# Attention of a one-core transformer block: written out batch by batch, value products lagging across groups, next heads loaded in portions

**Profile.** How to read it: one execution, slowest core, us unless ns; L and a number is a source line. 1 busy time by engine, 2 the same in 40 slices (tenths; PEclk the granted TensorE clock), 3 DMA queues, 4 the chain that set the end, 5 groups by cost and what they waited for, 6 DMA issues and landing times. The chain is left out here.

```text
span 1581.0 us, 29127 instructions
## 1 busy us (share of the span) xinstructions
PE 1410.5 (89%) x9874; PEld 871.5 (55%) x9874; DVE 1071.8 (68%) x1963; ACT 798.6 (51%) x1038; POOL 477.8 (30%) x451
## 2 busy tenths in 40 slices
PE   2879995999999799998999999999998997999964
PEld 1457774888888655444445444445444443444243
DVE  7498884444444397887676887877887787788134
ACT  1235443444444304675564675664765665666731
POOL 3734443111111167997998300000000000000013
PEclk9689996999999855999796999996998998999988
DMA  8889996222228158119118008007017026001035
GB/s 284 294 294 335 337 324 233 94 93 93 93 93 133 56 157 139 52 55 144 56 53 149 28 9 115 15 17 115 9 28 108 9 32 106 10 9 44 16 100 201
DMA packets 120213, 179.19 MB, mean 113 GB/s; under 512 B 12369, under 2 KB 77650, under 8 KB 116754
## 3 DMA queue, kind: packets, MB, share of 16 engines
q1 hardware_dynamic: 112402, 156.52, 37.8%
q0 software_dynamic: 7680, 20.98, 5.0%
HBM read 96.98 MB, written 75.76 MB: 109 GB/s over the span
## 5 line engine op out<-in xcount | busy, mean ns | idle before, releaser
L1362 DVE TENSOR_REDUCE tops<-p_m 128x1 f32<-128x512 f32 (+3 forms) x1280 | 699.7, 604 | 174.7 <-PE p_m L1439 85.2
L1327 ACT ACTIVATE probs<-p_s 128x1024 f32<-128x1024 f32 (+3 forms) x640 | 549.7, 896 | 389.9 <-PE p_s L1428 210.3
L1439 PE MATMUL p_m<-ks,qs 48*128 48x512 f32 (+3 forms) x1280 | 529.2, 481 | 55.6 <-DMA qs<-top_part 19.1
L1439 PEld LDWEIGHTS p_m<-ks,qs 48*128 48x128 f32 x1280 | 252.1, 208 | 363.3 <-DVE tops L1362 281.3
L1450 PE MATMUL p_s<-qs,ks 50*128 50x512 f32 (+3 forms) x1280 | 433.7, 451 | 4.1 <-ACT probs L1327 2.7
L1488 PE MATMUL p_y<-probs,vs 128*32 128x512 f32 (+3 forms) x2560 | 319.9, 579 | 0.0
L1450 PEld LDWEIGHTS p_s<-qs,ks 50*128 50x128 f32 x1280 | 222.1, 204 | 32.7 <-ACT probs L1327 26.9
L1635 POOL TENSOR_TENSOR mix<-mix,x_kept 128x1024 f32<-128x1024 f32 x8 | 18.8, 2351 | 673.2 <-DVE mix L1628 673.2
L1428 PE MATMUL p_m<-hide_q,pick_row 64*128 64x128 bf16 x1024 | 154.3, 240 | 0.0
L1428 PE MATMUL p_s<-hide_k,pick_row 64*128 64x128 bf16 x1024 | 139.3, 234 | 0.0
L941 DVE TENSOR_TENSOR hid_e<-p_eu,gelu_e 128x512 f32<-128x512 f32 x64 | 44.3, 692 | 119.7 <-ACT gelu_e L897 119.6
(11 more groups left out here) (209 smaller groups left out, 1948.1 us busy)
## 6 DMA issues: line engine op xcount, KB each, us to landing
xb<-zeros SPq DMA_DIRECT2D x8, 1024.0 KB, 6.1
qkh<-q_high SPq DMA_DIRECT2D x32, 256.0 KB
qkl<-q_low SPq DMA_DIRECT2D x32, 256.0 KB
v<-v_out SPq DMA_DIRECT2D x8, 1024.0 KB, 6.4
rows<-xb SPq DMA_DIRECT2D x8, 1024.0 KB, 7.4
ob<-e_out SPq DMA_DIRECT2D x8, 1024.0 KB, 5.6
qs<-qkh SPq DMA_DIRECT2D x32, 256.0 KB
ks<-qkh SPq DMA_DIRECT2D x32, 256.0 KB
```

The source lines that it names most:

```text
L1327: s_.activation(probs[s % 3][:, 2 * r:2 * r + 2, 0:w], p_s[r][:, :, 0:w], ACT.Exp).then_inc(p_ready, 1)
L1362: v.tensor_reduce(tops[j % 2][:, h % 2 * HP + h // 2, t % TC, c:c + 1], p_m[unit[0] % MB][:, 0:w], AX.X, ALU.max).then_inc(max_read, 1)
L1439: mm = t_.matmul(out[:, 0:w], qs[bb][rows, p, t * P:(t + 1) * P], ks[bb][rows, p, c * CH:c * CH + w], start=True, stop=c != j)
```

**Timings so far.**

- median of 3 runs (lowest, highest): 1575.78 us (1566.72, 1576.12)
- profiled execution, its own time: 1582.78 us
- its span, first to last instruction: 1581.0 us
- mean granted TensorE clock: 0.898 of full

**Task.**

```python
xn = _layernorm(x, axis=-1)
# attention
q, k, v = (xn @ Wq.T + bq, xn @ Wk.T + bk, xn @ Wv.T + bv)      # split in 16 heads of 16
q, k = apply_rope(q), apply_rope(k)
att = where(tril, q @ k.T / sqrt(16), -inf)                     # 2048 x 2048 for each head
s = (softmax(att) @ v) @ Wo.T + bo
# experts
g = silu(combined_or_fallback(xn))
out = x + s * g
```

**Patch.**

1. The hardware loop over groups is gone in `attend`: all engines have the eight groups as straight-line code, with constants in the waits.
2. The groups go batch by batch: four of batch 0, then four of batch 1. Buffers `qs`, `ks`, `vs` are chosen by the group's parity.
3. The value products lag two steps throughout: those of a group's two last steps stand after the first two steps' scores of the next group. `probs` has 4 buffers in place of 3, and ACT waits for the product 3 steps back, not 2.
4. LAG is 22 in place of 20, so each `turn` comes two steps earlier: chunks 2, 3, 0, 1 after steps 2, 18, 22, 30.
5. SP issues the 12 pieces of the next heads in three portions of four: at the group's start (once the scores of the group before are made), after `tops_in` of chunk 2, and, with the values, after `y_out` of chunk 0. The store of the former group's last chunk stands behind the first portion.
6. Sums and reciprocals: batch 0's 16 heads in group 4, batch 1's first 12 in group 7, each head its own DMA in and out; the reciprocals are placed after step 11 as before. Batch 1's last four heads stay in `finish`.
7. x isn't kept. GpSimd fetches each of its 32 tiles with one more DMA (128 KB), and `finish` loads it again in 8 DMAs of 512 KB: four after the last sums' store, four in its loop.

```diff
 def heads_piece(sp, a, into, sem, hg, b, n):
+    w, rest = divmod(n, 2 * KP)
+    part, e = divmod(rest, 2)
...
+    sp.dma_start(into[w][first:first + HD].bitcast(F32), src[e]).then_inc(sem, 16)
...
-        LAG = 20
+        LAG = 22
+        GROUPS = [(b, hg) for b in range(B) for hg in range(NG)]
+        ALL = len(GROUPS) * S
+        DEEP = 4
...
+            for g in range(len(GROUPS)):
+                follows = g + 1 < len(GROUPS)
                 if follows:
-                    sp.wait_ge(rows_set, 4)
-                    sp.wait_ge(pv_done, count(i, b, S, 0, CREDIT))
-                    load(i, b, 1 - b)
-                if last:
-                    (sums_in_early, sums_in_late)[b]()
-                tops_in(b, 2, count(i, b, UNITS, group_turn[2], HEAD_UNITS))
-                y_out(i, b, 0)
-                y_out(i, b, 1)
...
+                    sp.wait_ge(rows_set, 4)
+                    if g:
+                        sp.wait_ge(s_made, 2 * S * g)
+                    heads(g + 1, 0, 4)
+                if g:
+                    y_out(g - 1, 3)
+                tops_in(g, 2)
+                if follows:
+                    heads(g + 1, 4, 8)
+                y_out(g, 0)
+                if follows:
+                    heads(g + 1, 8, PIECES)
+                    if g:
+                        sp.wait_ge(pv_done, S * g)
+                    load_values(g + 1)
+                for b in range(B):
+                    if g == B * NG // 2 * (b + 1) - b:
+                        all_stored(g - 1)
+                        for hg in range(NG - b):
+                            sums_in(sp, a, sums[b][hg * HG * C:(hg + 1) * HG * C], hg, b, C, sums_loaded[b])
+                y_out(g, 1)
+                tops_in(g, 3)
+                if follows:
+                    tops_in(g + 1, 0)
+                y_out(g, 2)
...
+                nc.gpsimd.dma_start(x_in[t % 2][:], xs[t]).then_inc(x_came[t % 2], 16)
...
+            for gs in range(ALL):
+                if gs >= 3 and (gs - 3) % S in ENDS:
+                    keep_y(gs - 3)
+                _, j, k = at_step(gs)
+                w = CH - P * max(k - TC * j, 0)
+                if gs >= DEEP:
+                    act.wait_ge(pv_done, gs - DEEP + 1)
...
+                for b in range(B):
+                    if n == (B * NG // 2 * (b + 1) - b) * S + LAG + ENDS[1]:
+                        dve.wait_ge(sums_loaded[b], 16 * (H - HG * b))
+                        v.reciprocal(inverse[b][:], sums[b][:]).then_inc(inv_ready, 1)
...
+            for gs in range(ALL):
+                n = gs + LAG
+                g, j, k = at_step(gs)
+                if n < ALL and n % S == 0:
+                    pe.wait_ge(in_loaded[n // S % 2], 16 * PIECES * (n // S // 2 + 1))
+                if k == 0:
+                    pe.wait_ge(top_stored[j], TOPS * (g + 1))
+                for r in range(2):
+                    pair(gs, n, r)
+                if gs % S == 2:
+                    pe.wait_ge(v_loaded[g % 2], 16 * (g // 2 + 1))
+                if gs >= 2:
+                    values(gs - 2)
+                if turn_after(n):
+                    turn(n)
+            values(ALL - 2)
+            values(ALL - 1)
...
 # finish
+            inv_out(sp, a, late[1], NG - 1, B - 1, P // HG, inv_stored)
+            for s in range(RING):
+                x_back(s)
...
                 sp.wait_ge(summed, s + 1)
+                if s + RING < NS:
+                    x_back(s + RING)
```

More of the change, by code:

```diff
@@ L33 @@
 K_PARTS = ("h", "l", "h")
-KS = len(Q_PARTS) * HD
+KP = len(Q_PARTS)
+KS = KP * HD
 KM = KS + 2
@@ L844, in pair @@
                     sp.wait_ge(ones_rows, 2)
-                    load_heads(sp, a, keep["heads"], keep["heads_loaded"], 0, 0, 0)
+                    for n in range(4 * KP):
+                        heads_piece(sp, a, keep["heads"], keep["heads_loaded"], 0, 0, n)
                 for u in range(2):
@@ L1088, in attend @@
         y = [sb(f"y{r}", [P, CH]) for r in range(2)]
-        early = [sb("early_sums", [(H - HG) * P // H, H * N // P]), sb("early_inv", [(H - HG) * P // H, H * N // P])]
-        late = [sb("late_sums", [P, HG * T // P]), sb("late_inv", [P, HG * T // P])]
-        x_all, mix = keep["x"], keep["mix"]
+        C = P // H
+        sums = [sb(f"sums{b}", [(H - HG * b) * C, T // C]) for b in range(B)]
+        inverse = [sb(f"inverse{b}", [(H - HG * b) * C, T // C]) for b in range(B)]
+        mix = keep["mix"]
         ex = sb("ex", [P, NT * E])
@@ L1128, in attend, with at_step, turn_after @@
         fall_in = [sem(f"fall_in{r}") for r in range(2)]
+        x_came = [sem(f"x_came{r}") for r in range(2)]
         mix_steps = sem("mix_steps")
         block = ctx.enter_context(nc.Block())
-        LOADS = 2 * (len(Q_PARTS) + len(K_PARTS))
+        PIECES = 4 * KP
+        TOPS = 16 * 2 * HG
         def half(h):
             return h // 2, h % 2 * HALF
[L1138 to L1178, removed]
+        def at_step(gs):
+            return (gs // S, *STEPS[gs % S])
+        def turn_after(n):
+            return 0 < n <= ALL and (n - 1) % S in ENDS
+        made, turned = 0, {}
+        for n in range(ALL + 1):
+            made += HG if n < ALL else 0
+            if turn_after(n):
+                made += 1
+                turned[(n - 1) // S, MAXES[(n - 1) % S][0]] = made
         @block.sync
         def _(sp):
-            open_up(sp, *y_stored)
             for dst, src in ((ident_f, "ident"), (pick_row, "pick_row"), (hide_q, "hide_after_row"),
@@ L1185, in _, with load_values, heads, tops_in @@
                 sp.dma_start(dst[:], a[src]).then_inc(c_loaded, 16)
[L1187 to L1197, removed]
+            def load_values(g):
+                b, hg = GROUPS[g]
+                sp.dma_start(vs[g % 2][:], a["v"][b * T:(b + 1) * T, hg * (HG * R):(hg + 1) * (HG * R)]
+                             .rearrange("(t p) c -> p t c", p=P)).then_inc(v_loaded[g % 2], 16)
+            def heads(g, first, last):
+                b, hg = GROUPS[g]
+                for n in range(first, last):
+                    heads_piece(sp, a, (qs[g % 2], ks[g % 2]), in_loaded[g % 2], hg, b, n)
+            def tops_in(g, j):
+                sp.wait_ge(max_read, turned[g, j])
                 for m in range(2):
@@ L1224, in sums_in_late, with all_stored @@
[L1224 to L1230, removed]
+            def all_stored(g):
+                for r in range(2):
+                    sp.wait_ge(y_stored[r], 16 * (CPB // 2) * (g + 1))
+            load_values(0)
+            tops_in(0, 0)
+            tops_in(0, 1)
+            for g in range(len(GROUPS)):
+                follows = g + 1 < len(GROUPS)
@@ L1266, in _ @@
+            all_stored(len(GROUPS) - 1)
         @block.gpsimd
@@ L1383, in _ @@
-            for n in range(LAG):
-                reduce(None, 0, n)
-                if n - 1 in ENDS:
-                    turn(None, 0, MAXES[n - 1][0])
-            def group(i, b, follows, last):
-                unit[0] = 0
-                for s, n, own in lead(follows):
-                    if n is not None:
-                        if n < S:
-                            reduce(i, b, n)
-                        if turns_at(n, own):
-                            turn(i, b, MAXES[(n - 1) % S][0])
-                    if last and s == ENDS[1]:
-                        dve.wait_ge(sums_in[b], 16 * (H - HG if b == 0 else HG))
-                        sums, inverse = late if b else early
-                        v.reciprocal(inverse[:], sums[:]).then_inc(inv_ready, 1)
```

293 lines of the change are left out of this document (122 added, 171 removed).

**Effect.** Run time went down by 2.6%.

| | before | changed |
|---|---|---|
| median of 10 runs (lowest, highest) | 1574.22 us (1563.91, 1592.07) | 1531.33 us (1525.24, 1541.33) |
| profiled execution, its own time | 1582.78 us | 1525.57 us |
| its span | 1581.0 us | 1523.7 us |
| mean granted clock | 0.898 | 0.931 |

The ratio is 0.9744, 95% interval 0.9714 to 0.9775: 43 us faster by the medians. The two profiled executions lie 57 us apart, since that of before was 8.6 us over its median and that of the changed kernel 5.8 under its own. Stage by stage these two differ so: up to the first maximum 550.6 and 550.9 us; from there to the first exponent 51.0 and 54.2; the eight groups (first exponent to last) 907.9 and 837.4; the rest 71.5 and 81.2. So 70.5 us came from the groups, 3.2 were paid ahead of them and 9.7 behind them.

The account below looks back on a forecast made before the run. It took PE, busy 89%, as near its limit, with gains only in few long pauses. Terms summed to -36.6: 1582.8 to 1546.2, and 1539 us as the profiled execution lay 7.0 above the median; 8-in-10 range 1514 to 1568.

Parts of the forecast that it names:

- Branches, -16.6: Start of groups 2 and 4 in `attend`: the pauses at the loop's branch go with straight-line code, -16.6 us.
- Chunk 2's maxima, -37: Step 12 of the groups: PE's wait goes whole, the maxima's DMAs being issued behind 1 MB instead of 4, -37.0 us.
- the low clock, -15: Groups 1 to 6: with PE never paused, the time lost at the low clock level comes back, -15 us.
- LAG, +4: Prologue and end of `attend`: two more steps of maxima before the first score +5.5, less 1.6 at the end, together +4.
- Handoff, -2: Between groups: the two last value products stand between scores, closing only PE's small gaps, -2 us.
- Code stalls, +9: Straight-line code of `attend`: three stalls of 3.5 us kept where code pages come under saturated DMA, +9 us.
- The sums, +12: Group 4's reciprocal: DVE waits for sums queued behind portion three and the values, low clock after it, +12 us, bounds 5 and 20.
- x, +6 and +2: Loading x again in `finish`, +6 us (bounds 0 and 14); GpSimd's extra DMA for each tile beside the groups, +2.
- no stall instead: Rival for groups: sums land as early as in group 6, no code page is late; 1517 to 1524 us, chance 0.14.
- some of it stays: Rival for groups: a third to a half of 52 us of waits and clock is given back elsewhere; 1555 to 1568, chance 0.11.
- portions don't help: Rival at chunk 2's maxima: small DMAs still land late, four pieces and a store filling SP's ring; 1580 to 1587, chance 0.10.
- slower, through code: Rival for `attend`: every code page that falls in saturated DMA stops PE, 90 us in place of 9; 1620 us, chance 0.05.

Follow-up runs that it names:

- the best kernel: The changed kernel with seven x loads early, three `probs` buffers, group 4's reciprocal after step 23, group 7's after the last maxima: 1499.42 us, ratio 0.9567.

**Why the prediction was right, and where its steps were not.**

The forecast of 1539 us was 8 us above the median of 1531.3, in range and of the right sign, and the main mechanism held. Several terms were off, and some in their cause. That only 8 us separate the two is in part luck: the sum said 1546.2 for the profiled execution, which took 1525.57, 20.6 us less. The forecast took 7.0 us off for that, as the profiled execution of the kernel before lay above its median; the changed kernel's lay 5.8 us below its own.

**Branches, -16.6.** Both pauses (3.05 and 3.24 us) went, but the term misread what followed them. Written out alone the loop gave 4.6 us, not 22. I had taken group 3's start, without a fall, for what a group does when nothing pauses. The run with only the loop written out shows the fall around step 3 with PE busy throughout.

**Chunk 2's maxima, -37, and the low clock, -15.** The mechanism was as put: the eight DMAs are issued at 932.39, 9.3 us after the portion's start at 923.06 (forecast 7), in 4.89 us (forecast 5), and PE has no wait on them. The load at once takes nearly all of the gain away, 37 us. But the 37.0 us that I had called mostly the wait at step 12 were only half that. The waits of the kernel before, up to 1440 us:

```profile
PE p_m L1439 <- DMA qs<-top_part: 19.1, 4, 9.0
```

The clock fell for 17 us behind three of these four, and the kernel with the load at once shows that this costs as well. The 15 us for the low clock, meant to come on top, rest on a misreading. I gave the clean piece of group 4, which starts at 1086.16, some 20 us at the low level. The slice behind that of the earlier trace rows has it low for 4 us only:

```profile
1090.00:1100.00 10.00, 9.99 (x78) 4.87 (x81) 6.67 (x14) 6.27 (x8) 0.00 (x0) 0.80 0.78 151
```

So that piece held some 8 us of it, 1.0 us by my own rate, or 6 in six groups. A clean group did get 3.9 us shorter than 107.43; beside that 1.0, LAG 22 has 1.2 of them and the carried products 0.6, as the runs without them show, and about one stays open. Together the two terms should be -52; with the branches -69. Groups 1 to 6 in fact went from 698.17 to 1355.67 - 720.81 = 634.86 us from store to store, -63.3, with the 12 us of the sums in it, so some 75 before that. A clean group takes 103.5 us, where 107.43 less 2.5 of low clock made 105.

**LAG, +4.** The price ahead of the groups was +3.2 for +5.5. But the term had no gain in it, and at LAG 20 the kernel is 12 us slower: each step is a little slower, the clock falls around step 7, and group 7 waits at step 24. Nothing in the kernel before shows LAG 22.

**Handoff, -2.** Mis-sized: without carried products 14 us are lost, 0.6 us a group in work and, in the trace, most of the rest in clock falls.

**Code stalls, +9.** This step failed. I took group 3's pauses of 2.04 and 1.48 us under saturated DMA for a price of straight code. No straight-line run has an idle piece of PE that "issue" ended of over 1.66 us in its groups, with the same DMA load beside it, and those of 1.66 are of the weight loads alone; the matmuls have none over 0.25. The Trainium skill, Runtime: NRT & Kernel Launch, Instruction fetch mechanics, ties fetch stalls to taken branches and calls the crossing of a block in straight code mostly hidden. These twelve traces agree with it. Why the loop's body paused in its middle, in group 3 and for 1.52 us in group 1, each time some 18 us behind the group's start, stays open.

**The sums, +12.** Right in place and size: DVE waited 7.70 us (forecast at least 8.7), the group took 12.4 us more than its neighbours, and moving the reciprocal took all of it away. In group 7 I had +1 and it was 3.7, by the best kernel, which has the reciprocal after the last maxima and no fall in that group: the reciprocal's 1.7 us were enough to bring the clock down.

**x, +6 and +2.** The last stage grew by 9.7 us, within the bounds. The place was wrong: moving the four loads ahead of `inv_first` gave nothing, and moving three of the loop's as well gave 7.3 us. For GpSimd's traffic I had 2, and groups 1 and 2 took 104.3 us each to the others' 103.5, which fits, though no run separates it.

So errors of both signs met. By the two profiled executions the eight groups gave back 70.5 us, where my terms for them make 48.2: 9 of the difference are the code term, and the rest lies in clean groups of 103.5 us for 105 and in groups 0 and 7, which got 7 us shorter where I had next to nothing. Ahead of the groups I had 2 us too much, in the last stage 4 too little. Of the rivals "no stall instead" had the code right and the sums wrong; "some of it stays", "portions don't help" and "slower, through code" didn't happen.

**What to carry to other kernels.**

A few small transfers that the compute engine waits for must not be issued behind megabytes on the same queue: cut the bulk load into portions and put the small ones between. A wait that isn't wanted soon, such as a reciprocal for a later stage, belongs where its engine is idle, not where its data may just have landed. When a change takes pauses away, look for what the clock does in the stretches without a pause before booking its return as a gain.

**What the runs showed of the hardware.**

The granted clock fell while PE was as busy as in stretches where it stayed up (9.63 of 10 us against 9.68), in the loop written out alone around step 3 of each group from 3 to 6. What decides it isn't settled: changing which maxima run beside which scores, and where two products stand, moved or removed the falls, and no run here separates further.
